# A two-layer graph-attention stack on one core: attention rows through DRAM instead of TensorE, scores and splits moved between engines, a new TensorE order

**Profile.** One profiled execution on the slowest core, in us unless ns is written; L12 is line 12 of the kernel. 1 busy time (PEld: TensorE's weight loads), 2 busy tenths in 40 slices (PEclk: granted clock), 3 DMA queues, 4 the chain that ended last, 5 costly groups with the idle time before them and its releaser, 6 DMA issues.

```text
span 2703.5 us, 62887 instructions
## 1 busy us (share of the span) xinstructions
PE 2573.6 (95%) x19072; PEld 2495.7 (92%) x19072; DVE 2403.2 (89%) x5876; ACT 1507.9 (56%) x3982; POOL 1452.4 (54%) x1045
## 2 busy tenths in 40 slices
PE   3999999999999999999999999999999999999996
PEld 3899999999999999999999999999999999999985
DVE  7789989989998998998998998998998999899885
ACT  2455555555555555555555555555555555555553
POOL 5455555555555555555555555555555555555542
PEclk8999999999999999999999999999999999999997
DMA  4011111111111111111111111111111111111100
GB/s 155 31 39 38 50 39 38 46 43 38 43 45 38 39 49 38 39 49 38 38 50 38 38 50 38 38 50 38 38 49 39 38 44 44 38 43 46 38 31 20
DMA packets 76975, 117.57 MB, mean 43 GB/s; under 512 B 8465, under 2 KB 24849, under 8 KB 76945
## 3 DMA queue, kind: packets, MB, share of 16 engines
q1 hardware_dynamic: 76944, 117.21, 13.0%
HBM read 83.62 MB, written 33.55 MB: 43 GB/s over the span
## 4 chain that ended last, share of the span: by engine, by line
PE 56%; DVE 22%; issue 18%; POOL 2%; DVEq 1%; ACT 1%; DMA 0%; POOLq 0%; SPq 0%
PE pair L289 27%; PE wide L289 13%; DVE h L722 5%; DVE ln L736 4%; PE heads L426 3%; DVE ht_lo L799 3%; PE heads L402 2%; PE score L359 2%; PE score L384 2%; PE wide L443 2%; DVE z L677 2%; PE pair L426 2%; DVE nmax L687 1%; DVE ln L742 1%; PE heads L407 1%
## 5 line engine op out<-in xcount | busy, mean ns | idle before, releaser
L961 POOL TENSOR_TENSOR xl_lo<-xl,xl_hi 128x1024 fp32r<-128x1024 f32 x128 | 420.7, 3286 | 608.9 <-ACT xl_hi L564 608.9
L289 PE MATMUL pair<-w_hi,ht_hi 128*128 128x258 f32 x2048 | 445.7, 299 | 48.2 <-DVE ht_lo L799 40.4
L289 PE MATMUL pair<-w_hi,ht_lo 128*128 128x258 f32 x2048 | 413.5, 283 | 0.0
L289 PE MATMUL pair<-w_lo,ht_hi 128*128 128x258 f32 x2048 | 413.0, 283 | 0.0
L973 POOL TENSOR_TENSOR wh_lo<-wh,wh_hi 128x516 fp32r<-128x516 f32 x128 | 166.5, 1301 | 450.9 <-ACT wh_hi L511 450.9
L289 PEld LDWEIGHTS pair<-w_hi,ht_hi 128*128 128x128 f32 x2048 | 324.0, 190 | 90.4 <-issue 79.4
L289 PE MATMUL wide<-w_hi,xt_hi 128*128 128x344 f32 x1536 | 350.2, 337 | 27.4 <-ACT w_hi L490 27.4
L693 DVE SCALAR_TENSOR_TENSOR e<-z 128x128 f32<-128x128 f32 (+1 forms) x384 | 371.0, 966 | 4.5
L289 PE MATMUL wide<-w_hi,xt_lo 128*128 128x344 f32 x1536 | 327.0, 321 | 0.0
L289 PE MATMUL wide<-w_lo,xt_hi 128*128 128x344 f32 x1536 | 325.5, 320 | 0.0
L289 PEld LDWEIGHTS pair<-w_lo,ht_hi 128*128 128x128 f32 x2048 | 318.8, 190 | 0.0
(11 more groups left out here) (123 smaller groups left out, 6695.8 us busy)
## 6 DMA issues: line engine op xcount, KB each, us to landing
xt<-in_x_t SPq DMA_DIRECT2D x128, 256.0 KB, 2.7
x_in<-in_x SPq DMA_DIRECT2D x128, 256.0 KB, 2.6
out<-res SPq DMA_DIRECT2D x128, 256.0 KB, 2.1
adj<-in_adj_t SPq DMA_DIRECT2D x128, 64.0 KB, 1.7
w_raw<-in_w SPq DMA_DIRECT2D x9, 512.0 KB, 3.7
h<-in_a_src SPq DMA_DIRECT2D x1, 512.0 KB, 4.6
ex<-in_a_dst SPq DMA_DIRECT2D x1, 512.0 KB, 6.4
xl<-in_w SPq DMA_DIRECT2D x1, 512.0 KB, 8.9
```

The source lines that it names most:

```text
L289: mm = pe.matmul(d, lhs[a], rhs[b](ch), start=(k == 0 and n == 0), stop=(k == kts - 1 and n == 2), skip_group_check=True)
L961: pool.tensor_tensor(xl_lo[:, :], xl[:, 0:HF], xl_hi[:, :], ALU.subtract).then_inc(xl_lo_s, 1)
```

**Timings so far.**

- time, median of 3 runs: 2706.5 us
- span of the profiled execution: 2703.5 us
- PE busy: 2573.6 us (95%), 19072 matmuls
- PE weight loads busy: 2495.7 us (92%)
- DVE busy: 2403.2 us (89%)
- ACT busy: 1507.9 us (56%)
- POOL busy: 1452.4 us (54%)
- DMA: 117.57 MB, 43 GB/s
- granted TensorE clock, 200 to 2500 us: 1.00
- chain that ended last, by engine: PE 56%, DVE 22%, issue 18%

**Computes.**

```python
def gat_layer(x, mask, W, a_src, a_dst, bias, concat):      # L0: once with 4 heads of 256, once with 1 of 512
    xl = (x @ W).reshape(B, N, H, F)
    asrc, adst = einsum('bnhf,hf->bnh', xl, a_src), einsum('bnhf,hf->bnh', xl, a_dst)
    e = leaky_relu(asrc[:, :, None, :] + adst[:, None, :, :], 0.2)
    attn = softmax(where(mask[..., None], e, NEG_INF), axis=1)
    out = einsum('bsdh,bshf->bdhf', attn, xl)
    ...
x = layernorm(x + gat_layer(elu(gat_layer(x, ...W1...)), ...W2...))    # mask = adj > 0 or diagonal
# L1: Wh = x @ W; e = leaky(s_i[:, :, None] + s_j[:, None, :]); masked softmax over axis 1
x = layernorm(x + leaky(attention @ Wh))                                # mask = adj > 0
```

**Patch.**

- The attention columns no longer go through `spread` on TensorE. The copied columns (`att1`, `att2`, `att3`) are stored to DRAM with 4-byte elements (`columns1` to `columns3`), and a second transfer reads them back broadcast to all 128 partitions (`back1` to `back3`). Both are issued by the sync engine's one in-order list, and the load waits for the store's completion.
- The sum with the mask moves from DVE to POOL (`scores1` to `scores3`), and the leaky relu with the other attention term becomes one ACT operation (Prelu with a bias) per head. The last leaky relu is one ACT operation and a POOL addition.
- `x2` and `wh` are no longer copied out of PSUM: ACT makes the high half and DVE the low half straight from PSUM. POOL no longer makes these two low halves.
- One mask per graph is made from `adj` rather than two, in a ring of four; the Newton step takes eps by itself.
- `av1` and `pt1` move one step later, `av2` and `pt2` too; `xw3` writes `heads`, `av3` writes `score`; every list of the engines is in a new order.
- The hardware loop is written out: all 132 steps are instructions of their own.

```diff
-    LOOP_FROM, LOOP_TO, STEPS = 6, B - 4, B + 4
+    RING = 4
+    STEPS = B + 4
...
-            with eng.Fori(LOOP_FROM, LOOP_TO, 2) as i:
-                step(i, 0)
-                step(i + 1, 1)
+            for i in range(STEPS):
+                step(i, i % RING)
...
+            def columns1(g, r):          # sync engine; 2 and 3 alike, with one column
+                    wait(sp, att1_s, g)
+                    wait_dma(sp, rows1_in, g - 2, c)
+                    sp.dma_start(att1_d[c].rearrange("h n -> n h"), att1[:, 0:H],
+                                 allow_slow_non_contiguous=True).then_inc(col1_out[c], 16)
+            def back1(g, r):
+                    wait_dma(sp, col1_out, g, c)
+                    wait(sp, z1_s, g - 1)
+                    sp.dma_start(rows1[:, :, :].rearrange("p h n -> p (h n)"),
+                                 rows(att1_d[c].rearrange("h n -> (h n)"), H * N)).then_inc(rows1_in[c], 16)
...
+            def step(i, r):              # sync engine
+                back3(i - 3, r - 3)
+                load_xt(i + 2, r + 2)
+                load_x(i, r)
+                load_adj(i + 2, r + 2)
...
+                columns1(i, r)
+                back1(i, r)
+                store_res(i - 4, r - 4)
+                columns2(i - 1, r - 1)
+                back2(i - 1, r - 1)
+                columns3(i - 2, r - 2)
...
+            def step(i, r):              # TensorE
+                xw1(i, r, [0, 1])
+                pt1(i - 1)
+                pt2(i - 2)
+                xw1(i, r, [2])
+                av1(i - 1)
+                av2(i - 2)
+                xw1(i, r, [3])
                 ht(i - 1)
...
                 av3(i - 3)
+                hw2(i - 1, [0, 1, 2, 3])
+                x1t(i - 2, r - 2)
+                hw2(i - 1, [4, 5, 6, 7])
+                xw3(i - 2, [0, 1, 2, 3])
...
+            def leaky1(g):               # ScalarE
+                    wait(act, z1_s, g)
+                    wait(act, p1_s, g - 1, H)
+                    for k in range(H):
+                        last = act.activation(e1[:, k, :], z1[:, k, :], ACT.Prelu, bias=att1[:, H + k:H + k + 1],
+                                              alpha=SLOPE)
...
+            def step(i, r):              # ScalarE
+                leaky2(i - 2)
+                exp2(i - 2)
+                xt_halves(i + 1, r + 1)
+                p1_halves(i - 1)
+                p2_halves(i - 2)
+                leaky3(i - 3)
                 exp3(i - 3)
+                elu_exp(i - 1, 0)
+                elu_exp(i - 1, 1)
+                p3_halves(i - 3)
+                root_guess(i - 2, ln2, mv2_s, lnv2_s, guess2_s)
+                ht_halves(i - 1, 0)
+                ht_halves(i - 1, 1)
+                leaky_out3(i - 3)
...
                 xl_halves(i)
                 x1_halves(i - 2)
+                root_guess(i - 3, ln3, mv3_s, lnv3_s, guess3_s)
+                leaky1(i)
+                x2_halves(i - 1)
+                exp1(i)
...
+                wh_halves(i - 2)
...
+            def step(i, r):              # VectorE
+                wh_rest(i - 3)
+                negative_max(i - 2, e2[:, :], nmax2[:, :], e2_s, nmax2_s, p2_s, 1)
+                denominator(i - 2, den2, rden2, p2_s, 1, y2_s, rden2_s)
+                p1_rest(i - 1)
+                p2_rest(i - 2)
+                negative_max(i - 3, e3[:, :], nmax3[:, :], e3_s, nmax3_s, p3_s, 1)
                 elu(i - 1, 0)
+                denominator(i - 3, den3, rden3, p3_s, 1, p3_lo_s, rden3_s)
                 elu(i - 1, 1)
+                p3_rest(i - 3)
+                residual2(i - 2, r - 2)
+                statistics(i - 2, ln2, y2, y2_s, bn2_s, mv2_s)
                 att_xl(i)
+                ht_rest(i - 1, 0)
+                newton(i - 2, ln2, guess2_s, step2_s, factor2_s, rstd2_s)
+                ht_rest(i - 1, 1)
+                normalise2(i - 2, r - 2)
                 bias_xl(i)
+                make_mask(i + 1, r + 1)
+                x1_rest(i - 2)
...
+                statistics(i - 3, ln3, y3, y3_s, bn3_s, mv3_s)
+                newton(i - 3, ln3, guess3_s, step3_s, factor3_s, rstd3_s)
+                normalise3(i - 3, r - 3)
+                negative_max(i, e1[:, :, :], nmax1[:, :], e1_s, nmax1_s, p1_s, H)
+                att_h(i - 1)
+                x2_rest(i - 1)
                 denominator(i, den1, rden1, p1_s, H, p1_n_s, rden1_s)
...
+                att_wh(i - 2)
...
+            def step(i, r):              # GpSimd
+                normalise_p1(i - 1)
+                scores2(i - 2, r - 2)
+                xt_rest(i + 1, r + 1)
+                scores3(i - 3, r - 3)
+                residual_bias(i - 1, r - 1)
+                make_mask0(i + 1, r + 1)
+                residual3(i - 3, r - 3)
+                scores1(i, r)
                 xl_rest(i)
```

More of the change, by code:

```diff
@@ L240, in load_x, with load_adj, store_res @@
                     sp.dma_start(x_in[:, c, :], x[g]).then_inc(x_in_s[c], 16)
-            def load_adj(g, c):
+            def load_adj(g, r):
+                c = r % 2
                 if live(g):
-                    wait(sp, mask_t_s, g - 2)
                     wait(sp, mask1_s, g - 2)
                     sp.dma_start(adj[:, c, :], adj_t[g]).then_inc(adj_in[c], 16)
[L248 to L254, removed]
+            def store_res(g, r):
+                c = r % 2
                 if live(g):
@@ new lines, in columns2, with back2 @@
+            def columns2(g, r):
+                c = r % 2
+                if live(g):
+                    wait(sp, att2_s, g)
+                    wait_dma(sp, rows2_in, g - 2, c)
+                    sp.dma_start(att2_d[c].unsqueeze(1), att2[:, 0:1],
+                                 allow_slow_non_contiguous=True).then_inc(col2_out[c], 16)
+            def back2(g, r):
+                c = r % 2
+                if live(g):
+                    wait_dma(sp, col2_out, g, c)
+                    wait(sp, z2_s, g - 1)
+                    sp.dma_start(rows2[:, :], rows(att2_d[c], N)).then_inc(rows2_in[c], 16)
@@ new lines, in columns3, with back3 @@
+            def columns3(g, r):
+                c = r % 2
+                if live(g):
+                    wait(sp, att3_s, g)
+                    wait_dma(sp, rows3_in, g - 2, c)
+                    sp.dma_start(att3_d[c].unsqueeze(1), att3[:, 0:1],
+                                 allow_slow_non_contiguous=True).then_inc(col3_out[c], 16)
+            def back3(g, r):
+                c = r % 2
+                if live(g):
+                    wait_dma(sp, col3_out, g, c)
+                    wait(sp, z3_s, g - 1)
+                    sp.dma_start(rows3[:, :], rows(att3_d[c], N)).then_inc(rows3_in[c], 16)
@@ L312, in xw1, with pt1, pt2, av1 @@
                     mm.then_inc(xw1_s, 1)
+            def pt1(g):
+                if live(g):
+                    wait(pe, p1_n_s, g)
+                    wait(pe, lr3_s, g - 3)
+                    for k in range(H):
+                        mm = pe.transpose(score[:, k * N:(k + 1) * N], p1_n[:, k, :], ident[:, :])
+                    mm.then_inc(pt1_s, 1)
+            def pt2(g):
+                if live(g):
+                    wait(pe, p2_s, g)
+                    wait(pe, x2_lo_s, g)
+                    pe.transpose(pair[:, 1, 0:N], p2[:, :], ident[:, :]).then_inc(pt2_s, 1)
+            def av1(g):
+                if live(g):
+                    wait(pe, p1_hi_s, g)
+                    wait(pe, xl_hi_s, g)
+                    wait(pe, xl_lo_s, g)
+                    wait(pe, wh_lo_s, g - 2)
+                    for half in range(2):
+                        for k in (2 * half, 2 * half + 1):
+                            for n, v in enumerate((xl_hi, xl_lo)):
+                                pe.matmul(heads[:, half, (k % 2) * F:(k % 2 + 1) * F], p1_hi[:, k, :],
+                                          v[:, k * F:(k + 1) * F], start=(k % 2 == 0 and n == 0), stop=False,
+                                          skip_group_check=True)
+                        if half == 0:
+                            wait(pe, p1_lo_s, g)
+                        for k in (2 * half, 2 * half + 1):
+                            mm = pe.matmul(heads[:, half, (k % 2) * F:(k % 2 + 1) * F], p1_lo[:, k, :],
+                                           xl_hi[:, k * F:(k + 1) * F], start=False, stop=(k % 2 == 1),
+                                           skip_group_check=True)
+                        mm.then_inc(av1_s, 1)
+            def ht(g):
+                if live(g):
+                    for half in range(2):
+                        wait(pe, h_s, g, 2, 1 - half)
+                        for k in range(4):
+                            f = half * 4 + k
+                            mm = pe.transpose(heads[:, half, k * P:(k + 1) * P], h[:, f * P:(f + 1) * P],
+                                              ident[:, :])
+                        mm.then_inc(ht_s, 1)
             def hw2(g, kts):
```

(217 more changed lines are left out.)

433 lines of the change are left out of this document (95 added, 338 removed).

**Effect.** Slower: a run takes 109.2% more time than it did.

The kernel after takes 5661.2 us (median of 4 runs, 5654.8 to 5668.2) against 2706.0 us before: 2.092 times as long, 95% interval 2.089 to 2.095. That is 2955 us more, 23.1 us for each of the 128 graphs. Forecast were 2885 us and at most 3040 us.

A forecast was written before the change was run, and what follows sets the result against it. TensorE was taken to bound the kernel: 19.3 us of work plus waits of 1.5 and 1.2 us make a 22.0 us step, 1.4 us more, about 180 us over 128 graphs. Predicted 2885 us, range 2650 to 3040 us.

The forecast's parts named there:

- the price of a transfer: In each attention row's two dependent DRAM transfers: the shortest transfer here takes 1.7 us.
- the forecast's own step of 22.0 us: One pipeline step after the change: 19.3 us of TensorE work plus waits of 1.5 and 1.2 us.
- one wait of 1.2 us: At TensorE's transpose of the second layer's attention result: the row's DRAM trip and softmax end some 1.2 us late.
- The first of the two waits: Before the second product: ScalarE reaches the split only behind the layer-norm guess, so TensorE waits 1.5 us.
- the forecast's 19.3 us: TensorE's work in a step without the broadcasts and the old 0.61 us wait, about 19.3 us.
- the 0.7 us of broadcasts: Broadcasts taken off TensorE each step: the four-head one 0.47 us, the two single ones about 0.11 us each.
- The second column is copied behind the first layer's maximum: Second layer's column copy follows the first scores' maximum; store through exponential then take about 5.6 us.
- The way to the other side: Written-out lists and a lighter VectorE run ahead, hiding both waits: step near 19.6 us, about 2580 us; faster 0.25.

**Why the direction was right and the size far off.**

**Main cause.** The attention columns are stored to DRAM as 4-byte elements side by side in rows of 512 bytes, and each such store takes 7.4 to 9.2 us to land; three of them stand in series in every step, 25.4 of its 43.6 us. With the same elements stored 512 bytes apart, the stores land in 1.9 to 2.1 us (medians) and the kernel takes 3318 us instead of 5661: 2343 of the 2955 us, 79%. In that run the loads read other DRAM rows; in a run that loaded what it had stored, in rows of 512 bytes, the loads were as fast (3.1 to 3.3 us) and the time was 3342 us. With no row through DRAM at all, and the sum with the mask back on VectorE, it was 3044 us: 274 to 298 us are the trips at their low price, and 338 us the rest of the change.

**The step that failed: the price of a transfer.** The prediction took 1.7 us, the landing of the mask's load, for each of the two transfers of a trip (a store of a column, then a load of it as a row). That load moves contiguous 512-byte lines, nothing like a column of 4-byte elements. The stores took 7.4 to 9.2 us and the loads 4.0 to 4.9 us, so a trip is 12 to 14 us and not 3.4 us. Put into the forecast's own step of 22.0 us, the second trip's measured 11.8 us in place of 3.4 would give an estimated 30.4 us; measured were 43.6 us, so the price is not the whole of it. The Trainium skill ("DMA: Bandwidth & Descriptors", Specifications) says that below 512 bytes the DMA engine does a read-modify-write. The runs do not show whether it did here, and small elements alone cost little: 128 of 4 bytes land in 1.9 us when they are apart, 128 rows of 512 bytes in 1.5 us. What costs is that many of them go side by side to the same row; distances between 4 and 512 bytes were not tried.

**A step that was missing: the trips are in series.** The prediction counted one wait of 1.2 us, for the second layer's row, as all that the trips cost beyond TensorE's work, and had no term for the third layer's. But the third store is issued behind the second load in the sync engine's in-order list and takes 9.2 us, and the third softmax stands ahead of the heads' exponential on ScalarE, from which the next first store follows. So the step is no longer TensorE's work with waits in it but a closed ring of three trips and the compute between them: 25.4 us of stores, the loads, and the rest make 43.6 us. When the first store alone was made fast (7.2 us shorter), 4.7 us came off the step, so the trips do stand in series, less what other waits take back.

**What was right.** Slower was forecast with a chance of 0.70, and for a reason that holds in part. The first of the two waits, 1.5 us before the second product because ScalarE reaches the split only behind the layer-norm guess, was measured at 1.61 to 1.62 us with the rows put back on TensorE and the sum with the mask on VectorE. TensorE's work there was 20.15 us a step, where the forecast's 19.3 us and the 0.7 us of broadcasts make 20.0. The second column is copied behind the first layer's maximum, as forecast: in that run its broadcast on TensorE, which the change itself does not have, waited 1.31 us for the copy. The two waits are 2.9 us a step against 0.61 us before, some 297 of the 338 us by which that run is slower than the kernel before; its 3044 us lie just over the forecast's upper bound of 3040 us even without the trips. The direction was therefore not luck alone, but most of the distance came from the stores, which the forecast had at a fraction of their price. The work taken off TensorE and VectorE is real (VectorE busy 1790 us instead of 2403 us) and bought nothing, because neither set the step any more.

**The way to the other side.** The prediction's strongest way to a faster kernel was that the written-out lists run ahead. Written out alone, the kernel before took 2880 us, 6.4% longer, with VectorE's normalising of x stretched from 0.54 to 2.60 us beside a GpSimd subtraction. With the rows on TensorE the rest of the change takes 3044 us, 12.5% longer than before, but not for that: there the normalising took 0.54 us again, and the step is held by the two waits of 1.6 and 1.3 us. What the written-out loop costs inside the new kernel was not tried.

**TensorE's clock.** In the kernel after the granted clock was 0.76 from 1000 to 2000 us, a mix of its two levels (1.2 and 2.4 GHz), with TensorE busy 55% of the time. With the elements apart it was 0.94 at 83% busy; windows of the kernel after, then of that run (us, busy us and instructions of PE, PEld, DVE, ACT, POOL, granted clock, DMA share, GB/s):

```profile
1000.00:2000.00 1000.00, 553.10 (x3289) 509.46 (x3289) 312.06 (x781) 287.81 (x800) 219.38 (x207) 0.76 0.16 29
```

```profile
1000.00:2000.00 1000.00, 830.51 (x5660) 783.31 (x5659) 550.63 (x1342) 496.58 (x1388) 380.44 (x358) 0.94 0.18 50
```

The clock rose with nothing changed but the stores' addresses and the rows that the loads read: it follows the waits and is not their cause.

**What to carry to other kernels.**

Price a DMA from a row of the same shape: its direction, its element size and where neighbouring elements go, not its bytes; where no such row exists, the range must be as wide as that ignorance. Before moving a row through DRAM, draw the ring of one pipeline step through all in-order lists, the sync engine's too, and count every trip that the ring holds, for a trip that is behind another in any list is in series with it. A column that must go through DRAM should not be scattered as single words into one short row; even spaced out, the three trips left this kernel at 3318 us, 23% over the one before.

**What the runs showed of the hardware that was not expected.**

- 128 elements of 4 bytes into one row of 512 bytes of DRAM landed in 7.4 to 9.2 us in the step shown, 512 into four such rows in 8.7 us; the same numbers of elements in rows of their own landed in 1.9 and 2.1 us, 128 rows of 512 bytes in 1.5 us. Four times the elements over four rows cost hardly more, which fits writes that queue up for each row; that mechanism itself was not tried.
- A broadcast load of 64 KB took 3.1 us (after 512-byte stores, or from the biases) and 4.6 us in the kernel after; a 256 KB one 3.3 and 4.7 us. With the first layer's store alone made fast, its load went back to 3.3 us while the others stayed at 4.6 us. Why a load is slow behind such a store is open.
- A VectorE operation of 0.54 us took 2.60 us when it began just behind a GpSimd operation, and ended about when that did. The mask operation of the kernel before took 1.71 us beside the same subtraction and 0.22 us away from it. Others kept their time beside it (a maximum over 512 columns, 0.69 us in both kernels); what sets them apart was not tried.
